# An adaLN transformer block: gate drains, weight splits, store issues and residual adds are placed elsewhere

**Profile.** One profiled execution on the slowest core, in us unless ns is written; L12 is line 12 of the kernel. 1 busy time (PEld: TensorE's weight loads), 2 busy tenths in 40 slices (PEclk: granted clock), 3 DMA queues, 4 the chain that ended last, 5 costly groups with the idle time before them and its releaser, 6 DMA issues.

```text
span 493.5 us, 11322 instructions; the slowest of 8 cores (481.9 to 493.5 us)
## 1 busy us (share of the span) xinstructions
PE 424.8 (86%) x3848; PEld 358.7 (73%) x3848; DVE 270.7 (55%) x604; ACT 187.4 (38%) x458; POOL 87.1 (18%) x81
## 2 busy tenths in 40 slices
PE   0588879898178698899888999999999999999995
PEld 0567768786157587788667778888888888888884
DVE  2689727876242676588965745673334442342224
ACT  2157247965232566477733233213111221111110
POOL 5312122422003988800000000000000000000000
PEclk9999979979777889899899999999999999999998
DMA  7995369846513269730110313010000100010001
GB/s 222 329 254 108 81 168 242 183 112 144 116 43 114 70 196 231 186 112 2 57 42 2 97 49 117 7 49 1 1 1 1 49 3 1 1 49 0 2 1 49
DMA packets 32385, 43.09 MB, mean 87 GB/s; under 512 B 3639, under 2 KB 22085, under 8 KB 32202
## 3 DMA queue, kind: packets, MB, share of 16 engines
q1 hardware_dynamic: 26987, 24.53, 19.9%
q0 software_dynamic: 2304, 8.82, 7.0%
q10 hardware_dynamic: 3039, 9.02, 6.2%
HBM read 30.28 MB, written 2.36 MB: 66 GB/s over the span
## 4 chain that ended last, share of the span: by engine, by line
PE 65%; DVE 8%; issue 8%; SPq 6%; ACT 6%; DMA 4%; POOL 1%; DVEq 0%; ACTq 0%; POOLq 0%
PE ps L1247 21%; PE ps L1272 20%; PE ps L1129 11%; SPq L480 5%; PE ps L1217 4%; DMA w_l<-L_cond_ada_w 3%; PE ps L1063 2%; PE ps L1180 2%; PE ps L1164 1%; ACT probs_h L745 1%; DMA stage_gates<-L_cond_proj_w 1%; DVE qkv_out L890 1%; ACT probs L737 1%; DVE stats L781 1%; PE ps L1171 1%
## 5 line engine op out<-in xcount | busy, mean ns | idle before, releaser
L1272 PE MATMUL ps<-big 128*128 128x288 f16 x864 | 116.3, 286 | 0.0
L1129 PE MATMUL ps<-xh,big 128*128 128x256 f16 (+1 forms) x504 | 80.6, 298 | 21.5 <-DVE stage_gates L905 12.5
L1272 PEld LDWEIGHTS ps<-big 128*128 128x128 f16 x864 | 84.4, 98 | 19.6
L770 ACT ACTIVATE big<-ps,f_bias 128x256 f32<-128x256 f32 x72 | 34.0, 474 | 165.4 <-PE ps L1247 162.2
L1129 PEld LDWEIGHTS ps<-xh,big 128*128 128x128 f16 (+1 forms) x504 | 51.9, 107 | 35.1 <-issue 26.4
L999 DVE CAST big<-big 128x256 f16<-128x256 f32 x72 | 21.0, 292 | 101.9 <-ACT big L770 101.9
L1247 PE MATMUL ps<-xh,w_h 128*128 128x256 f16 x360 | 62.8, 273 | 0.0
L1247 PE MATMUL ps<-xh,w_l 128*128 128x256 f16 x360 | 58.9, 273 | 0.0
L1247 PE MATMUL ps<-xl,w_h 128*128 128x256 f16 x288 | 43.2, 273 | 0.0
L1247 PEld LDWEIGHTS ps<-xh,w_h 128*128 128x128 f16 x360 | 35.2, 98 | 5.8
L1247 PEld LDWEIGHTS ps<-xh,w_l 128*128 128x128 f16 x360 | 35.2, 98 | 4.1
(11 more groups left out here) (135 smaller groups left out, 662.1 us busy)
## 6 DMA issues: line engine op xcount, KB each, us to landing
big<-qkv_out SPq DMA_DIRECT2D x128, 64.0 KB
stage_gates<-L_cond_fc_w SPq DMA_DIRECT2D x9, 576.0 KB, 4.2
big<-L_cond_qkv_w ACTq DMA_DIRECT2D x7, 640.0 KB, 18.8
tok<-L_cond_fc_w POOLq DMA_DIRECT2D x6, 576.0 KB, 5.8
w_l<-L_cond_ada_w ACTq DMA_DIRECT2D x4, 576.0 KB, 10.9
w_l<-L_cond_ada_w POOLq DMA_DIRECT2D x4, 576.0 KB, 8.8
out<-tok SPq DMA_DIRECT2D x3, 576.0 KB, 2.8
tok<-x_blocks ACTq DMA_DIRECT2D x1, 1152.0 KB, 26.8
```

The source lines that it names most:

```text
L770: act.activation(gelu[:, m % 3, :], ps[:, fc1_bank(m), 0:QT], ACT.Gelu, bias=f_bias[:, m:m + 1], scale=1 / WSCALE).then_inc(gelu_done, 1)
L1129: last = pe.matmul(ps[0:m, bank, 0:QT], wa[:, 0:m], xa[:, quarter(a)], start=(i == 0), stop=(i == PASSES - 1))
L1272: last = pe.matmul(ps[:, 2 * u + k, 0:HALF], ga[:, m % 3, u * P:(u + 1) * P], wa[:, m, k * HALF:(k + 1) * HALF], start=(m == 0 and i == 0) ...
```

**Old kernel.**

- time, median of 3 runs: 495.66 us (495.28 to 496.55)
- the profiled execution: 495.24 us
- its span, slowest core (core 4): 493.5 us (the cores: 481.9 to 493.5)
- busy: PE, DVE, ACT, POOL: 424.8, 270.7, 187.4, 87.1 us

**Task.**

```python
ada = silu(c) @ ada_w + ada_b
shift_msa, scale_msa, gate_msa, shift_mlp, scale_mlp, gate_mlp = split(ada, 6, axis=1)
x = x + gate_msa[:, None, :] * attention(modulate(layernorm(x), shift_msa, scale_msa), qkv_w, qkv_b, proj_w, proj_b)
x = x + gate_mlp[:, None, :] * mlp(modulate(layernorm(x), shift_mlp, scale_mlp), fc1_w, fc1_b, fc2_w, fc2_b)

def attention(x, qkv_w, qkv_b, proj_w, proj_b):      # per token: a 16 x 16 attention over the heads
    n, t, d = x.shape                                # H = 16 heads, DH = 36
    qkv = (x @ qkv_w + qkv_b).reshape(n, t, 3, H, DH)
    q, k, v = qkv[:, :, 0], qkv[:, :, 1], qkv[:, :, 2]
    attn = softmax(einsum('nthd,ntkd->nthk', q * DH ** -0.5, k), axis=-1)
    out = einsum('nthk,ntkd->nthd', attn, v)
    return out.transpose(0, 2, 1, 3).reshape(n, t, d) @ proj_w + proj_b

def mlp(x, ...): return gelu(x @ fc1_w + fc1_b) @ fc2_w + fc2_b      # hidden width 2304
```

**Patch.** Eighteen units come ahead of the attention rounds in place of 17, and round 5 has none beside it. In the three rounds with a gate step (10, 11, 12) the gate's matmuls come first of the fills, and the gate and the first of the two units are drained in the same round. The splits of the later weight jobs move: job 11 (projection weight) from round 10 to 12, job 12 from 11 to 13, job 13 (first MLP weight) from 13 to 14, job 14 from 14 to 15. One of the ada loads is issued in round 4, not 5. Of the first quarter's 40 stores, 16 are issued by Pool's queue and not by SP's, with semaphores of their own. The additions of 12 projection halves to x (tiles 2 to 7) go from VectorE to Pool.

```diff
-TILES_BESIDE = [2, 2, 2, 2, 2, 1, 0, 2, 2, 2, 2, ...
+ROTATED = 15
+TILES_BESIDE = [2, 2, 2, 2, 2, 0, 0, 2, 2, 2, 2, ...
-ADA_LOADS = {1: (0, 5), 2: (1, 6), 3: (2, 7), 4: (3, 8), 5: (4,)}
+ADA_LOADS = {1: (0, 5), 2: (1, 6), 3: (2, 7), 4: (3, 8, 4)}
-JOB_AFTER = [8, 10, 11, 13, 14, 16, 18, 29, 30]
+JOB_AFTER = [8, 12, 13, 14, 15, 16, 18, 29, 30]
-BESIDE = ["B2", "Y1", "B3 W1", "", "B4", "L", "B5 L", "L", "B6 L", "L", "Y2", "", "W2", "", "Y3", "", ""]
+BESIDE = ["B2", "Y1", "B3 W1", "", "B4", "L", "B5 L", "L", "B6 L", "L", "Y2", "", "W2", "", "Y3", "", "", ""]
...
         if i in GATES_BESIDE:
-            fills.insert(1, ("G", GATES_BESIDE[i], 0))
+            fills.insert(0, ("G", GATES_BESIDE[i], 0))
+        here = max(1, len(fills) - 1)
...
-            "u": fills[:1], "h": copies[:1], "g": added[1], "v": fills[1:],
+            "u": fills[:1], "h": copies[:here], "g": added[1], "v": fills[1:],
...
-        behind = copies[1:]
+        behind = copies[here:]
...
+        def by_pool(f, r):
+
+            return r == (2 if f < 2 * FULL else 1) if f != 2 * FULL else r >= 3
...
-                    send(a, b)
+                    send(sp, qkv_stored, a, b, lambda f, r: a > 0 or not by_pool(f, r))
...
+                if step == "H" and a == 0:
+
+                    if b == V_TILE:
+                        pool.wait_ge(wq_low, PAIRS)
+                    pool.wait_ge(u_low, b + 1)
+                    send(pool, qkv_pooled, a, b, by_pool)
...
             deviations(NQ)
+            for step, a, b in order:
+                if step == "F" and a >= TQ:
+
+                    n = 2 * a + b
+                    cols = slice(b * HALF, (b + 1) * HALF)
+                    if b == 0 and a in (4, 6):
+                        pool.wait_ge(xres_in[a // 2 - 1], 16)
+                    pool.wait_ge(p_gated, n + 1)
+                    pool.tensor_tensor(tok[:, a, cols], tok[:, a, cols], projected[:, :], ALU.add).then_inc(x1_done, 1)
...
-                if step == "F":
+                if step == "F" and a < TQ:
```

More of the change, by code:

```diff
@@ L64 @@
 LATE_FROM = 20
-TILES_BESIDE = [2, 2, 2, 2, 2, 1, 0, 2, 2, 2, 2, 2, 2, 2, 0, 2, 2, 2, 2, 2, 2, 2, 0, 0, 0, 0, 0, 0, 0, 0, 0, 0]
+ROTATED = 15
+TILES_BESIDE = [2, 2, 2, 2, 2, 0, 0, 2, 2, 2, 2, 2, 2, 2, 0, 2, 2, 2, 2, 2, 2, 2, 0, 0, 0, 0, 0, 0, 0, 0, 0, 0]
 HALVES_BESIDE = [0, 0, 0, 0, 0, 0, 0, 0, 0, 0, 0, 0, 0, 0, 0, 0, 0, 0, 0, 0, 0, 0, 1, 1, 1, 1, 1, 1, 1, 1, 0, 1]
-ADA_LOADS = {1: (0, 5), 2: (1, 6), 3: (2, 7), 4: (3, 8), 5: (4,)}
+ADA_LOADS = {1: (0, 5), 2: (1, 6), 3: (2, 7), 4: (3, 8, 4)}
 ADA_AFTER = {1: "W3", 3: "J0", 4: "J5 J1", 5: "J6 J2", 6: "J7", 7: "J3 J8", 8: "J4", 9: "J9"}
 GATES_BESIDE = {10: 0, 11: 1, 12: 2}
-JOB_AFTER = [8, 10, 11, 13, 14, 16, 18, 29, 30]
+JOB_AFTER = [8, 12, 13, 14, 15, 16, 18, 29, 30]
 NORM_AFTER = 30
-BESIDE = ["B2", "Y1", "B3 W1", "", "B4", "L", "B5 L", "L", "B6 L", "L", "Y2", "", "W2", "", "Y3", "", ""]
+BESIDE = ["B2", "Y1", "B3 W1", "", "B4", "L", "B5 L", "L", "B6 L", "L", "Y2", "", "W2", "", "Y3", "", "", ""]
 TAIL = ("Q32 T31 P0 O30 R0 Q33 P1 O31 F0 Q34 P2 R1 X0 X1 F1 I0 X2 I1 N0 R2 X3 I2 N1 X4 I3 F2 I4 N2 P3 N3 R3 P4 N4 F3 R4 "
@@ L274, in block_kernel @@
         qkv_stored = [sem(f"qkv_stored{s}") for s in range(OUT)]
+        qkv_pooled = [sem(f"qkv_pooled{s}") for s in range(OUT)]
         mask_in = [sem("mask_in0"), sem("mask_in1")]
@@ L390, in block_kernel, with pooled_done @@
         SENT = [6 if f == 2 * FULL else 3 if f < 2 * FULL else 2 for f in range(FT)]
+        POOLED = [3 if f == 2 * FULL else 1 for f in range(FT)]
         def stores_done(n):
-            return sum(16 * SENT[u % FT] for u in range(n % OUT, n + 1, OUT))
+            return sum(16 * (SENT[u % FT] - (POOLED[u] if u < FT else 0)) for u in range(n % OUT, n + 1, OUT))
+        def pooled_done(n):
+            return sum(16 * POOLED[u] for u in range(n % OUT, min(n + 1, FT), OUT))
         def stored_order(dst, src, top, f):
@@ L420, in second_bank @@
             return BANK_O if c == 0 and k % 2 else BANK_T
-        BEFORE = len(BESIDE)
         fill_banks, fill_before, last_use = {}, {}, {}
         for n, at in enumerate(at for at in order if at[0] in "UPG"):
-            bank = n % 3 if n < BEFORE else min((0, 1), key=lambda k: last_use[k][0])
+            bank = n % 3 if n < ROTATED else min((0, 1), key=lambda k: last_use[k][0])
             fill_banks[at], fill_before[at] = bank, last_use.get(bank, (None, None))[1]
@@ L433, in block_kernel, with send, rows @@
         COLUMN_BANKS = (0, 1, BANK_V)
+        def send(engine, signals, a, f, chosen):
+            u, s = a * FT + f, a % 2
+            high, low = qkv_out[:, u % OUT, 0, :], qkv_out[:, u % OUT, 1, :]
+            def rows(part, first, end, dst):
+                engine.dma_start(dst, part[first:end]).then_inc(signals[u % OUT], 16)
+            if f < 2 * FULL:
+                k, half, at = f // FULL, f % FULL // 2 * PAIR, f % 2 * ROWS
+                for r, part in enumerate(((low, high, high), (high, high, low))[k]):
+                    if chosen(f, r):
+                        rows(part, 0, P, qk_in[r * DH + at:r * DH + at + ROWS, s, k, half:half + PAIR])
+            elif f == 2 * FULL:
+                for k, parts in enumerate(((low, high, high), (high, high, low))):
+                    for r, part in enumerate(parts):
+                        if chosen(f, 3 * k + r):
+                            rows(part, k * REM, (k + 1) * REM, qk_in[r * DH + 2 * ROWS:(r + 1) * DH, s, k, :])
+            elif f < FT - 1:
+                half, at = (f - V_TILE) // 2 * PAIR, (f - V_TILE) % 2 * ROWS
+                for r, part in enumerate((low, high)):
+                    if chosen(f, r):
+                        rows(part, 0, P, v_in[r * DH + at:r * DH + at + ROWS, s, half:half + PAIR])
+            else:
+                for r, part in enumerate((low, high)):
+                    if chosen(f, r):
+                        rows(part, 0, REM, v_in[r * DH + 2 * ROWS:(r + 1) * DH, s, :])
+        def by_pool(f, r):
+            return r == (2 if f < 2 * FULL else 1) if f != 2 * FULL else r >= 3
         G_MAIN = 512
@@ L471, in _ @@
             LAG = 4
[L473 to L496, removed]
             for n, (step, a, b) in enumerate(order):
@@ L714, in _ @@
                         act.wait_ge(qkv_stored[n % OUT], stores_done(n - OUT))
+                        if n - OUT < FT:
+                            act.wait_ge(qkv_pooled[n % OUT], pooled_done(n - OUT))
                     dst = qkv_out[:, n % OUT, 0, :]
@@ L965, in _ @@
                     dve.tensor_tensor(projected[:, :], ps[:, fill_bank("P", a, b), 0:HALF], gates[:, 0, cols], ALU.mult).then_inc(p_gated, 1)
-                if step == "F":
+                if step == "F" and a < TQ:
                     n = 2 * a + b
                     cols = slice(b * HALF, (b + 1) * HALF)
-                    if b == 0 and a in (0, 4, 6):
-                        dve.wait_ge(xres_in[max(0, a // 2 - 1)], 16)
+                    if n == 0:
+                        dve.wait_ge(xres_in[0], 16)
                     dve.wait_ge(p_gated, n + 1)
@@ L975, in _ @@
                         dve.wait_ge(x1_done, n + 1)
-                        if a < TQ:
-                            statistics(a)
+                        statistics(a)
                         if a == TQ - 1:
@@ L1154, in _ @@
                             pe.wait_ge(qkv_stored[u % OUT], stores_done(u))
+                            if c == 0:
+                                pe.wait_ge(qkv_pooled[u % OUT], pooled_done(u))
                     if a == 0:
-                        pe.wait_ge(u_low, BEFORE - BEFORE % 3)
+                        pe.wait_ge(u_low, ROTATED)
                         pe.wait_ge(ln1_low, len(early_turns))
```

**Estimate beforehand.** Up to about 240 us, single waits spread by every engine's program order, not matmuls, bound the kernel. Terms 5 + 1.5 + 10 + 1 + 3 + 0.5 - 4 = 17 us gave 478.5 us, range 472 to 487 us.

**After the run.** Change in run time: -4.7%.

The kernel takes 472.9 us in the median, against 496.0 us before (here the median of four executions): a ratio of 0.9533 (95% interval 0.9513 to 0.9553), or 23.1 us. Some executions of every kernel are several per cent longer, mostly with the cores of one die at a lower clock, and they are left out of all times here; only the trace of the kernel with the gates put back is of such an execution (490.6 us). The profiled execution took 473.24 us; its slowest core, core 3, spans 471.4 us.

The account below looks back on a forecast made before the run.

Parts of the forecast that it names:

- The split of the projection weight: ScalarE stands 9.9 us at a load issued at 125.1 us, PE idles 10.2 us; splitting two rounds later gains 10 us.
- 1 us of clock: Extra gain at the projection weight's split: after the idle gap PE ran 8 matmuls in 1.86 us against 1.28 us.
- The gate drains: Waits of 2.35 us at the second gate and something like it at the third; drained in the round, 3 us gained.
- The start of attention: PE idles 5.3 us for the last of SP's 46 stores; sharing issue with Pool gains 5 us, plus clock.
- the slow clock behind it: Behind PE's gap at the start of attention, 1 to 2 us of clock to gain, summed as 1.5 us.
- the first wait: At the start of attention, PE idles 5.3 us for the last store SP issues; 5 us taken as gain.
- late stores of Pool: Stores issued by Pool may land late; one of the new waits for which 4 us in all is taken off.
- The new waits: Job 13's later split leaves its buffer's next load little more than one round, and Pool's stores may land late; minus 4 us.
- The additions on Pool: Additions to x for projection halves take 0.77 us each on Pool, a quarter of 3.07 us; gain 0 to 1 us.

**Why the prediction was right, and where a step was not.**

The forecast was 478.5 us, in a range of 472 to 487 us, against 496 us before; 472.9 us was measured, just inside the range.

**The main cause.** Two parts of the change, and nothing else of it, bring 19 of the 23 us: with only the weight jobs split in later rounds, and the gates computed first and drained in their own round, the kernel before took 477.2 us. The stretch from round 10 to round 14 fell from 47.8 to 28.9 us with them. The jobs are worth about 10 us (485.1 to 489.1 us with them alone, 8.8 us when they were put back into the changed kernel) and the gates about 9 us (486.1 to 477.2 us; 6.7 us in the median when they were put back into the changed kernel, in runs of 477.8 to 483.9 us). Stores on two queues are worth 5.5 us in the changed kernel (478.4 us with all of them on SP's queue), and the remaining parts take back about 1 us of that.

**The split of the projection weight: right.** The forecast had ScalarE stand 9.9 us at a load issued too late, all engines behind it, and gave 10 us and 1 us of clock for the split two rounds later. The runs show 8.8 to 10 us. With the jobs alone the stretch from round 10 to 14 was 10.1 us shorter, 9.0 us of it idle time of PE and 1.1 us busy time (core 6). With the jobs put back into the changed kernel, ScalarE waited 7.1 us on that load and PE 7.4 us on a drain behind it.

**The gate drains: the step that was mis-sized.** The forecast named the mechanism, but took "3 us of 4.5" for it. It is 8.9 us. First, a wait was hidden: at the first gate PE was idle 10.2 us, and all of it was put down to the weight; with the weight out of the way, 2.4 us of idle time remain there, so the three gates' waits are 6.8 us (4.7 and 2.1), not 4.5. All of them go, and a wait of 1.8 us for VectorE's last sum of the adaLN weights, which the first gate reads, comes in their place. Second, the clock was charged only for the long gap. With jobs moved and gates not, PE was busy 29.3 us in rounds 10 to 14 at a granted clock of 0.86; with the gates drained in their rounds, 25.5 us at 0.94, for the same matmuls. That is 3.8 us more, as the median over the cores too. The Trainium skill, page "TensorE: Matmul & The Clock Gate", section "A second HAM failure mode: psum-queue depth-cycling", says that a PE that idles briefly and often between groups of matmuls, as it cycles through banks, swings between half and full clock. The trace agrees on six of the eight cores: PE's waits on the gates were 2.1 to 2.4 us there, and 8 matmuls of a unit took 1.78 us and 1.54 us beside those in 1.03 us. On the other two cores the same waits cost almost no clock (26.0 us busy at 0.95).

**The start of attention: the wait was right, its price too high, and a wait behind it not foreseen.** The forecast took 5 us for PE's wait for the last store and 1 to 2 us for the slow clock behind it, 6.5 us in all. PE's wait, 4.9 to 6.0 us on the cores, is gone, and rounds 0 to 4 run at a granted clock of 1.00 where it was 0.86 to 0.92, 2.3 us less. But attention starts only 2.4 us sooner, with one more unit ahead of it, which the forecast took to fit into idle time; so the start and the first four rounds gain 4.6 us. The forecast also took the 46 stores in 34.5 us for the time of an issue, 0.75 us; the median issue took 0.59 us. And rounds 4 to 10 give 2.4 us back: work arrives sooner, and a drain of ScalarE then waits for the landing of stores of six units before, 2.7 to 5.4 us in the cores, where it was 0.5 to 1.4 us. What the second queue brings, 5.5 us, is to a good part that these waits aren't 3.1 to 10.8 us, as they are when eighteen units are put first and SP issues all stores. The forecast spoke only of the first wait and, in passing, of late stores of Pool. The Trainium skill, page "DMA: Bandwidth & Descriptors", section "Issuing engines are not separate DMA queues", says that issuing on several engines saves only the issuing time, since all transfers share the same 16 DMA engines. The trace fits both halves: the issue cost of some 0.6 us a store leaves SP, and in rounds 0 to 4 the DMA engines' mean busy share was 0.95 or more on every core with two queues, while the stores in flight still had to land.

**The new waits: seen, but the loss lay elsewhere.** The forecast took off 4 us, above all for the next load into the buffer of job 13 (the first MLP weight, split a round later). ScalarE now waits for exactly that load, 0.4 to 3.8 us on the eight cores, and not at all before; on the timeline of core 3 after the change:

```profile
157.00 0.37 SPq L509 DMA_DIRECT2D tok<-L_cond_fc_w  x1
...
163.82 1.16 ACT L730 ACTIVATE w_h<-tok 128x1152 f16<-128x1152 f32 x1 [3.85 <-DMA tok<-L_cond_fc_w]
```

But the wait costs little. With the jobs put back into the changed kernel it is gone from every core, and rounds 14 to 24 still took 49.6 us of 50.0; with the jobs moved alone it is there, and they took 47.9 us against 47.3. So it is worth about 0.5 us. What was lost is 2.4 us in rounds 4 to 10, by the waits on stores above, and 2.7 us in rounds 14 to 24. In these PE was busy 42.9 us against 41.5 us before for as many matmuls (granted clock 0.94 against 0.98, medians of the cores), and idle 1.4 us more; what causes it stays open. That the two losses add up to 5.1 us, near the 4 us of the forecast, is luck.

**The additions on Pool: about right.** Forecast were 0.77 us each and 0 to 1 us in total; they take 0.79 us, and the stretch from round 24 to the MLP is 1.5 us shorter (48.0 to 48.7 us in every kernel that has this part, 50.2 to 50.7 us in those that lack it). The part wasn't run alone, so the 1.5 us are not shown to be its own.

**The whole.** The forecast's terms were 6.5, 11, 3, 0.5 and -4 us, 17 in sum (from 495.7 us that gives 478.7 us, not 478.5). The runs show 4.6, 10, 8.9, 1.5 and -5.1 us for them, about 20 us. So the gates came out 6 us too low and the start 2 us too high, and that the measured time still lies in the range is in part luck. In the median core the span falls by 19.5 us. A further 2.6 us come from the slowest core lying closer to the others; no term of the forecast was for that.

**What to carry to other kernels.**

A step in an in-order list that waits for a load stops every engine, so read the load's issue time and put the step past its landing; ask at once which buffer that frees later, and what waits for it. A long wait hides shorter ones behind it: before a gain is summed, look for the same dependence elsewhere in the loop (here at the second and third gate) and count it at every place, the one under the long wait too. Look also at what short gaps do to the clock: compare the busy time of the same matmuls in two stretches, and on all cores, since the same gaps slowed six cores here and left two alone. And a wait that a change brings need not cost its length: take it out again and see whether the stretch gets shorter.

**What the runs showed of the hardware.**

Short gaps can cost in clock, and don't always: the kernel with the jobs moved and the gates not has three gaps of 2.1 to 2.4 us (6.8 us) in the stretch of rounds 10 to 14, with the gates' small matmuls beside them. On six of its cores the granted clock there is 0.86 or 0.87 and PE is busy 29.2 to 29.4 us; on the other two, with the same three gaps, it is 0.95 and 26.0 us. The gate gaps aren't needed for it either: in the changed kernel, core 3 has one unit at the lower level (8 matmuls in 1.87 us at 119.0 us) behind waits of 1.84 and 0.32 us, and its stretch takes 30.3 us. The other seven cores have the same wait of 1.8 us, keep a clock of 0.94, and take 28.8 or 28.9 us.

Pool issued a store of 64 KB in 0.53 to 0.65 us, about as fast as SP with a median of 0.6 us, while the forecast had taken 0.78 us from its issue of a load of 576 KB.
